# Tokens sorted by expert into 64-slot tiles, in place of four dense experts

### Which function is being tuned?

```python
def _L0_xattn_ref(hidden_states, token_ids, Wg, Wu, Wd):
    B, S, D = (4, 512, 256)
    E = 4
    F = 1024 // E
    VOCAB = 12500
    tokens_per_expert = VOCAB // E
    tid = jnp.clip(token_ids, 0, VOCAB - 1)
    expert_ids = jnp.minimum(tid // tokens_per_expert, E - 1)
    out = jnp.zeros_like(hidden_states)
    for e in range(E):
        g = jax.nn.silu(jnp.einsum('bsd,fd->bsf', hidden_states, Wg[e]))
        u = jnp.einsum('bsd,fd->bsf', hidden_states, Wu[e])
        y = jnp.einsum('bsf,df->bsd', g * u, Wd[e])
        out = jnp.where((expert_ids == e)[..., None], y, out)
    return out
...
x = _layernorm(x + _L0_attn_ref(x, ...), axis=-1)
x = _layernorm(x + _L0_xattn_ref(x, itok_BxS_13_99985, ctx_2048, ctx_2048, ctx_2048), axis=-1)
x = _layernorm(x + _L0_ffn_ref(x, ...), axis=-1)
```

### What was edited?

A plan is made once for all batches: each token's expert from its id, its rank within the expert by a matmul with a triangle of ones, the first tile of each expert, the token's slot, and the expert of each tile. With 64 slots a tile and at most one part-filled tile per expert, seven tiles per batch always suffice. Per batch, a one-hot matrix (`put`) gathers the normed tokens into 448 slots, the tiles run two side by side on columns 0 to 63 and 64 to 127 of TensorE, in fp32 with one pass of weights, and a second one-hot matrix (`back`) scatters the results. Each tile's weights are fetched by SyncE from an address that it reads from the plan, into a ring of 14 buffers. The routing product on GpSimd, the split expert weights and the `fill` and `warm` matmuls are gone. `ORDER` is now one flat list per engine over all four batches, and the shared banks are four. The end of TensorE's list stands here for the lists.

```diff
+TS = 64
+NTILE = S // TS + E - 1
+SLOTS = NTILE * TS
+TPG = P // TS
+NGRP = -(-SLOTS // P)
+GROUPS = ((0, 1), (2, 3))
+RING = 14
...
+        ("expert", 2, 1), ("attnt", 3, 0), ("attnt", 3, 1), ("up", 1, 0), ("hidt", 2, 0), ("wo", 3, 0),
+        ("hidt", 2, 1), ("down", 2, 0), ("down", 2, 1), ("wo", 3, 1), ("scatter", 2, 0), ("scatter", 2, 1),
+        ("ffn", 1, 0), ("ffn", 1, 1), ("gather", 3, 0), ("gather", 3, 1), ("x2t", 2, 0), ("x2t", 2, 1),
+        ("expert", 3, 0), ("expert", 3, 1), ("up", 2, 0), ("hidt", 3, 0), ("gate", 2, 0), ("gate", 2, 1),
+        ("hidt", 3, 1), ("down", 3, 0), ("down", 3, 1), ("ffn", 2, 0), ("ffn", 2, 1), ("scatter", 3, 0),
+        ("scatter", 3, 1), ("x2t", 3, 0), ("x2t", 3, 1), ("gate", 3, 0), ("gate", 3, 1), ("up", 3, 0),
+        ("ffn", 3, 0), ("ffn", 3, 1),
...
-SHARED = 3
+SHARED = 4
...
+        def by_tiles(pe, ps, b, lhs, grps):
+            for n, grp in enumerate(grps):
+                for k in range(ND):
+                    for t in range(tile_rows(grp) // TS):
+                        j = TPG * grp + t
+                        last = pe.matmul(ps[TS * t:TS * (t + 1), n * D:(n + 1) * D],
+                                         lhs[:, k, TS * j:TS * (j + 1)], w_ex[:, (NTILE * b + j) % RING, k, :],
+                                         start=(k == 0), stop=(k == ND - 1), tile_position=(0, TS * t))
+            return last
...
+                elif name == "fetch_ex":
+                    sp.wait_ge(s["plan_done"], PLANNED)
+                    last_use = NTILE * b + i - RING
+                    if last_use >= 0:
+                        used_in, at = divmod(last_use, NTILE)
+                        sp.wait_ge(s["down_mm"], 2 * used_in + (1 if at // TPG in GROUPS[0] else 2))
+                    e = sp.value_load(tile_expert[0:1, b, i:i + 1], min_val=0, max_val=E - 1)
+                    load(w_ex[:, (NTILE * b + i) % RING, :, :],
+                         a["w_ex"][bass.ds(e, 1), :, :].rearrange("o p (k f) -> p (o k) f", k=ND),
+                         ld_ex[c])
...
+                elif name == "gather":
+                    ps = take_shared(pe, step)
+                    pe.wait_ge(s["put_done"], b + 1)
+                    pe.wait_ge(s["x1_done"], NT * (b + 1))
+                    for t in range(NT):
+                        last = pe.matmul(ps[:, 0:SLOTS], x1[:, t, i * P:(i + 1) * P], put[:, t, :],
+                                         start=(t == 0), stop=(t == NT - 1))
                 elif name == "expert":
                     ps = take_shared(pe, step)
-                    pe.wait_ge(s["w_lo"], i + 1)
-                    for t in range(NT):
-                        wait_shared(pe, ("x1t", b, t))
-                    for m in range(ND):
-                        cols = slice(m * P, (m + 1) * P)
-                        last = three_pass(pe, ps[:, m * S:(m + 1) * S],
...
+                    for k in range(ND):
+                        wait_shared(pe, ("gather", b, k))
+                    pe.wait_ge(ld_ex[c], 16 * NTILE * (b // 2 + 1))
+                    by_tiles(pe, ps, b, xg, GROUPS[i]).then_inc(s["gate_mm"], 1)
+                elif name == "hidt":
+                    ps = take_shared(pe, step)
+                    pe.wait_ge(s["hid_done"], 2 * b + i + 1)
+                    wide = 0
+                    for k in range(ND):
+                        for grp in GROUPS[i]:
+                            n = tile_rows(grp)
+                            last = pe.transpose(ps[:, wide:wide + n], hid[0:n, grp, k * P:(k + 1) * P],
+                                                ident[0:n, 0:n])
+                            wide += n
...
                 elif name == "down":
...
+                    by_tiles(pe, ps, b, hid_t, GROUPS[i]).then_inc(s["down_mm"], 1)
+                elif name == "scatter":
...
+                    for grp in range(NGRP):
+                        n = tile_rows(grp)
+                        last = pe.matmul(ps[:, 0:D], back[0:n, grp, i * P:(i + 1) * P], y_ex[0:n, grp, :],
+                                         start=(grp == 0), stop=(grp == NGRP - 1))
...
+                elif name == "xg":
...
+                    act.activation(xg[:, i, :], ps[:, 0:SLOTS], ACT.Copy).then_inc(read, 1)
...
+                elif name == "put":
...
+                    for t in range(NT):
+                        last = dve.tensor_scalar(put[:, t, :], places, slot[:, t, b:b + 1], None, ALU.is_equal)
+                    last.then_inc(s["put_done"], 1)
+                elif name == "back":
...
+                    for grp in range(NGRP):
+                        last = dve.tensor_scalar(back[:, grp, :], slot_row[:, b, :], rows_at[:, grp:grp + 1], 0.5,
+                                                 ALU.is_equal, ALU.mult)
...
-                elif name == "route":
...
-                    for k in range(ND):
-                        last = pool.tensor_tensor(sq[:, n % 2, k, :], sq[:, n % 2, k, :],
-                                                  route[:, i, b * S:(b + 1) * S], ALU.mult)
```

More of the change, by code:

```diff
@@ L145 @@
 }
-ONCE = ("w_high", "w_low", "routing")
 def steps(engine):
[L151 to L156, removed]
-SHARED = 3
-SHARED_USES = {"project": 1, "maxrow": 1, "pv": 1, "heads": 1, "attnt": 1, "wo": 1, "x1t": 1, "expert": 1, "x2t": 1,
-               "up": 1, "gate": 1, "ffn": 1}
+    yield from ORDER[engine]
@@ L165, in shared_use @@
+SHARED = 4
+SHARED_USES = {"rank": 1, "slots": 1, "project": 1, "maxrow": 1, "pv": 1, "heads": 1, "attnt": 1, "wo": 1, "gather": 1, "expert": 1,
+               "hidt": 1, "down": 1, "scatter": 1, "x2t": 1, "up": 1, "gate": 1, "ffn": 1}
 def shared_use():
@@ L209, in decoder_layer @@
         half_power = sb("half_power", [P, NT])
-        route = sb("route", [P, E, B * S], BF16)
+        tok = sb("tok", [P, NT, B], I32)
+        plan = sb("plan", [P, SLOTS + NGRP])
+        places, rows_at = plan[:, 0:SLOTS], plan[:, SLOTS:]
+        at_least = sb("at_least", [P, NT, E + 1, B])
+        member = sb("member", [P, NT, E, B], BF16)
+        n_up, n_tiles = sb("n_up", [P, E, B], I32), sb("n_tiles", [P, E, B], I32)
+        first_tile = sb("first_tile", [P, E, B])
+        spot, own_spot = sb("spot", [P, NT, E, B]), sb("own_spot", [P, NT, E, B])
+        slot = sb("slot", [P, NT, B])
+        slot_row = sb("slot_row", [P, B, S])
+        reached = sb("reached", [1, E - 1, B, NTILE])
+        two_reached = sb("two_reached", [1, B, NTILE])
+        tile_expert = sb("tile_expert", [1, B, NTILE], I32)
+        put = sb("put", [P, NT, SLOTS])
+        back = sb("back", [P, NGRP, S])
         x_bo = sb("x_bo", [P, B * NT, D])
@@ L232, in decoder_layer @@
         x1, x2 = sb("x1", [P, NT, D]), sb("x2", [P, NT, D])
[L233 removed]
+        xg = sb("xg", [P, ND, SLOTS])
         x2t_hi, x2t_lo = sb("x2t_hi", [P, ND, S], F32R), sb("x2t_lo", [P, ND, S], F32R)
[L235 to L237 removed]
+        th, sq, hid = (sb(n, [P, NGRP, D]) for n in ("th", "sq", "hid"))
+        hid_t = xg
+        y_ex = th
         up_t = sb("up_t", [P, ND, S])
@@ L262, in decoder_layer @@
         s = {n: sem(n) for n in names}
-        z_done, stats_done, mv_done, veps_done, rstd_done = (
-            [sem(f"{n}{k}") for k in range(3)] for n in ("z_done", "stats_done", "mv_done", "veps_done", "rstd_done"))
+        stats_done, mv_done, veps_done, rstd_done = (
+            [sem(f"{n}{k}") for k in range(3)] for n in ("stats_done", "mv_done", "veps_done", "rstd_done"))
         moved = [[sem(f"moved{i}_{c}") for c in range(2)] for i in range(3)]
@@ L269, in decoder_layer @@
         shared_read = [sem(f"shared_read{i}") for i in range(SHARED)]
-        late_weights = [(w_ex[:, :, e, :], w_ex_hi[:, :, e, :], w_ex_lo[:, :, e, :]) for e in range(E)]
-        late_weights += [(w_up[:, :, :], w_up_hi[:, :, :], w_up_lo[:, :, :]),
-                         (w_gx[:, :, :], w_gx_hi[:, :, :], w_gx_lo[:, :, :])]
+        late_weights = [(w_up, w_up_hi[:, :, :], w_up_lo[:, :, :]),
+                        (w_gx, w_gx_hi[:, :, :], w_gx_lo[:, :, :])]
         MOVED = 16 * NPART
@@ L309, in xt_low, with tile_rows, even_blocks @@
                               ALU.subtract).then_inc(signal, 1)
+        def tile_rows(grp):
+            return min(P, SLOTS - grp * P)
+        def even_blocks(grps):
+            if tile_rows(grps[0]) == tile_rows(grps[-1]):
+                return ((tile_rows(grps[0]), slice(grps[0], grps[-1] + 1), 0, len(grps)),)
+            return tuple((tile_rows(grp), slice(grp, grp + 1), n, 1) for n, grp in enumerate(grps))
+        def by_tiles(pe, ps, b, lhs, grps):
[7 more added lines that the diff above has]
+            return last
         def wait_xt_lo(eng, b):
@@ L341, in _ @@
             load(xt[:, :, 1, :], xt_view[:, :, 1, :], ld_xt[1])
+            load(masks[:, :], a["masks"], ld["mask"])
+            load(ident[:, :], a["ident"], ld["mask"])
+            load(plan[:, :], a["plan"], ld["tok"])
```

(168 more changed lines are left out.)

363 lines of the change are left out of this document (218 added, 145 removed), and 7 rows, old and new, of the table ORDER.

### What did one profiled run look like?

The page is one execution under the profiler, slowest core; times in us unless marked ns, Lnnn a source line. Parts: engine busy times, 40 slices in busy tenths (PEclk is TensorE's granted clock), DMA queues, the critical chain, the costliest instruction groups (busy, mean ns, idle before and its releaser), DMA issues.

```text
span 184.2 us, 3177 instructions
## 1 busy us (share of the span) xinstructions
PE 158.8 (86%) x1020; PEld 120.6 (65%) x1020; DVE 135.2 (73%) x311; ACT 79.9 (43%) x174; POOL 96.7 (53%) x148
## 2 busy tenths in 40 slices
PE   6638978697968899899999999999999889997860
PEld 2418535463545798648889884689984579985850
DVE  1496899699799998896988595677366678465562
ACT  4312221496853847225565532567751424510220
POOL 7022107148974786966438563474894531953002
PEclk9996999999999999999999999999999999999798
DMA  5747343359912001021200000100001000010001
GB/s 153 249 171 218 85 123 77 109 143 268 255 36 73 0 14 34 0 68 50 61 0 4 0 0 8 50 4 0 2 11 50 2 0 0 4 39 18 0 0 59
DMA packets 15696, 11.22 MB, mean 61 GB/s; under 512 B 2176, under 2 KB 15168, under 8 KB 15680
## 3 DMA queue, kind: packets, MB, share of 16 engines
q1 hardware_dynamic: 15536, 10.50, 20.0%
q0 software_dynamic: 144, 0.52, 0.7%
HBM read 6.01 MB, written 1.05 MB: 38 GB/s over the span
## 4 chain that ended last, share of the span: by engine, by line
PE 33%; POOL 12%; issue 11%; DVE 9%; ACT 3%; POOLq 0%; DVEq 0%; ACTq 0%
POOL sq L938 6%; PE down_ps L537 5%; PE shared L298 4%; PE shared L300 4%; PE shared L299 4%; PE shared L480 3%; PE shared L504 3%; POOL rstd L897 3%; PE sc_ps L469 3%; PE shared L567 2%; DVE hid L819 2%; POOL probs L925 2%; PE shared L512 2%; PE max_ps L441 1%; POOL veps L892 1%
## 5 line engine op out<-in xcount | busy, mean ns | idle before, releaser
L775 DVE TENSOR_REDUCE mx<-max_ps 128x2 f32<-128x512 f32 (+1 forms) x48 | 31.6, 682 | 3.9 <-PE max_ps L441 3.6
L582 ACT ACTIVATE probs<-sc_ps 128x512 f32<-128x512 f32 x48 | 27.4, 598 | 12.2 <-PE sc_ps L469 12.0
L925 POOL TENSOR_SCALAR_AFFINE_SELECT probs<-probs 128x512 f32<-128x512 f32 x32 | 21.5, 687 | 20.2 <-ACT probs L582 20.1
L537 PE MATMUL down_ps<-w_ex,hid 128*128 128x256 f32 x128 | 29.9, 381 | 1.1 <-DVE hid L819 1.1
L537 PEld LDWEIGHTS down_ps<-w_ex,hid 128*128 128x128 f32 x128 | 23.8, 190 | 5.3 <-DVE hid L819 2.2
L938 POOL TENSOR_TENSOR sq<-sq,route 128x256 f32<-128x256 f32 x32 | 23.5, 757 | 5.9 <-ACT sq L651 5.1
L892 POOL TENSOR_SCALAR veps<-mv 128x1 f32<-128x1 f32 x24 | 6.4, 266 | 34.6 <-DVE mv L681 34.0
L819 DVE SCALAR_TENSOR_TENSOR hid<-th,sq 128x512 f32<-128x512 f32 x16 | 14.7, 920 | 9.2 <-POOL sq L938 8.5
L298 PE MATMUL shared<-x1t_hi,w_ex_hi 128*128 128x256 f32 x64 | 19.4, 304 | 0.0
L441 PE MATMUL max_ps<-k_st,q_st 96*128 96x128 bf16 (+1 forms) x128 | 18.2, 245 | 0.0
L299 PE MATMUL shared<-x1t_lo,w_ex_hi 128*128 128x256 f32 x64 | 18.0, 282 | 0.0
(11 more groups left out here) (102 smaller groups left out, 356.6 us busy)
## 6 DMA issues: line engine op xcount, KB each, us to landing
q_st<-qk_parts SPq DMA_DIRECT2D x48, 64.0 KB, 2.6
xt<-in_x_t SPq DMA_DIRECT2D x4, 256.0 KB, 3.2
w_ex<-in_w_ex SPq DMA_DIRECT2D x1, 1024.0 KB, 12.9
x_bo<-in_x SPq DMA_DIRECT2D x1, 1024.0 KB, 5.6
out<-y_out SPq DMA_DIRECT2D x8, 128.0 KB, 1.8
k_st<-qk_parts SPq DMA_DIRECT2D x24, 32.0 KB, 3.2
hid<-in_tok POOLq DMA_DIRECT2D x1, 512.0 KB, 7.6
tabs<-in_tabs SPq DMA_DIRECT2D x1, 385.5 KB, 4.8
```

What stands on the lines that cost most here:

```text
L537: last = pe.matmul(down_ps[:, t, :], hid[:, n % 2, k, t * P:(t + 1) * P], w_ex[:, k, i, :], start=(i == 0 and k == 0 and t == 0), stop=(i ...
L582: act.activation(probs[:, i, :], sc_ps[n % 2][:, :], ACT.Exp, scale=SCALE)\
L775: dve.tensor_reduce(mx[:, c, int(u > 0), h:h + nh], max_ps[n % 2][:, :].rearrange("p (h k) -> p h k", h=nh), AX.X, ALU.max).then_inc(s["ma ...
L925: pool.affine_select(out=block_p, in_=block_p, compare_op=ALU.is_ge, fill=0.0, base=0, pattern=[[0, R], [1, P]], channel_multiplier=-1)\
```

### How fast was the old version?

| | before |
|---|---|
| time, median of 3 runs | 185.67 us (183.04 to 187.44) |
| span of the profiled execution | 184.2 us |
| TensorE matmul (PE), busy | 158.8 us (86%) |
| TensorE weight load (PEld), busy | 120.6 us (65%) |
| VectorE (DVE), busy | 135.2 us (73%) |
| GpSimd (POOL), busy | 96.7 us (53%) |
| ScalarE (ACT), busy | 79.9 us (43%) |
| DMA, moved | 11.22 MB |

### What did the forecast say?

TensorE was taken to set the pace: 85 us of dense expert work leave and 62 us come, so 185.7 - 23 = 163 us, plus 2 us of end hand-offs, 165 us, range 152 to 182; VectorE's floor about 150 us.

### Faster or slower?

Run time went up by 7.3%.

| | before | after |
|---|---|---|
| time, median | 184.64 us (4 runs) | 197.66 us (196.60 to 198.78, 4 runs) |
| ratio to before | | 1.0731, 95% interval 1.0629 to 1.0833 |
| span of the profiled execution | 184.2 us | 195.6 us |
| PE busy | 158.8 us | 172.0 us |
| DVE busy | 135.2 us | 131.6 us |

The account below looks back on a forecast made before the run.

Parts of the forecast that it names:

- TensorE sets the pace in the middle of the kernel: Between 80 and 100 us TensorE is busy for all 20 us at full granted clock, VectorE for 16.7 us.
- The new stages: Four sorted stages on TensorE: expert and down 30 us, gather 13, scatter 15, more transposes and plan about 4; 62 in all.
- The work that goes: Dense experts on TensorE: 55.4 us of three-pass projections and 29.9 us of down projections, 85.3 us of 158.8.
- 23 us of relief: TensorE in the expert stages: 85 us leave, 62 us come, nearly all the relief inside the full stretch.
- One us of TensorE relief is one us of time: The 23 us taken off TensorE come off the kernel's time in full: 185.7 - 23 = 163 us.
- VectorE keeps its 135 us: VectorE's work hardly changes, so it becomes the fullest engine and sets a floor of about 150 us with start and tail.
- The 28 fetches are hidden: Expert weights fetched 28 times, 3.2 us per 256 KB, 90 us of transfers, hidden if they run ahead.
- The rival in the forecast: Eviction hand-offs between sorted stages and a shared fetch queue stall some 6 us a batch, ending near 188 us; slower: 0.11.
- the forecast's sum: Whole kernel: 185.7 us less 23 us of TensorE relief, plus 2 us for longer hand-offs at the end: 165 us.
- the plan itself: Priced together with more transposes at about 4 us of added TensorE work.

### Why was the prediction wrong?

The forecast was 165 us, and the kernel took 197.7 us. The main cause of the loss: the sorted stages give TensorE more work than the dense experts did, about 10 us (62.6 us against 52.5, counted by steps, the time from the start of one record to the start of the next), in a stretch of a hundred microseconds in which TensorE has no idle time (busy for 99.97 of the 100 us from 60 to 160). Three runs show that this work is paid for: 10.4 us of matmuls with unused results, added to the dense kernel's expert stages, made it 9.4 us slower (194.4 us); the sorted kernel with its scatter alone in one pass in place of fp32, 10.1 us less by steps, fell from 197.7 to 189.7 us (in its profiled execution 1.9 us of that came ahead of the first scatter); and with gather and scatter both in one pass it fell to 185.2 us, the time of the kernel before. The last run took more off TensorE (15.7 us of busy time) than the change had added.

Point by point:

- TensorE sets the pace in the middle of the kernel: right, before and after (busy for all 20 us from 80 to 100 us in both).
- The new stages: expert and down 30 us, gather 13 us, scatter 15 us, a few us of transposes. Right in size: 28.8, 12.1 and 15.4 us by steps. The two column tiles of a pair do run together: 28 records of a stage take 3.60 us, 0.129 us each, where an fp32 record of full width takes 0.216 us.
- The work that goes, 19.4 + 18.0 + 18.0 = 55.4 us for the three-pass projections: this step failed. The three numbers are busy times of three groups whose records alternate and overlap. A record is 0.28 us long and the next starts after 0.12 us, so 192 records cost 23 us. The Trainium skill (Perfetto Trace Analysis, the note at its head) calls matmul busy time a bad metric for how close a kernel comes to its limit, because matmuls are pipelined; the 0.28 us records at 0.12 us steps are such an overlap. The forecast summed 85 us that go and 62 us that come to 23 us of relief; by steps it is 52.5 us that go and 62.6 us that come, 10 us of burden.
- In other words, fewer multiplications did not make less TensorE time. The dense projections ran as three passes at 0.12 us for 256 columns; the tiles, the gather and the scatter run in fp32 at 2 records of 0.216 us, 3.6 times one pass. The Trainium skill (FP8 and Floating Point Precision, TensorE Precision Notes) gives four passes for true fp32; the 3.6 measured here is a little less. Side by side, the tiles bring expert and down from 51 to 29 us by steps, a gain of 22 us; gather and scatter, which the dense kernel lacks, cost 27.5 us, and the rest of the 10 us is transposes and slot rows.
- One us of TensorE relief is one us of time: not so for the kernel before. With only the first of the three passes in its dense projections, about 15 us less by steps, it gained 2.0 us. So even a true relief of 23 us need not have given 23 us.
- VectorE keeps its 135 us: right (131.6), but it did not become the fullest engine, since TensorE got fuller.
- The 28 fetches are hidden: they land in 2.9 us each (median), and the list of waits has no wait of TensorE for them among its longest.
- The rival in the forecast, 6 us of stalls a batch in the hand-offs and 188 us in all, had the right direction for the wrong reason, and was 10 us short: between 60 and 160 us TensorE does not stall at all (99.97 us busy).
- The `fill` and `warm` matmuls do not appear in the forecast's sum. Without them the kernel before takes 189.4 us in place of 185.4, and its granted clock between 20 and 40 us is 0.59, the 1.2 GHz level for most of that stretch, where it was 1.00 (2.4 GHz).

What stays open is the rest of the loss, some 3 to 4 us beside the TensorE work. The traces point to the stretch ahead of 60 us (the kernel before, then after: stretch, length; busy us of PE, PEld, DVE, ACT, POOL; clock, DMA):

```profile
0.00:60.00 60.00, 45.91 (x277) 28.61 (x277) 47.92 (x95) 26.10 (x56) 27.55 (x38) 0.97 0.53 151
```

```profile
0.00:60.00 60.00, 45.05 (x236) 28.02 (x236) 46.19 (x97) 21.50 (x44) 23.88 (x33) 0.77 0.47 129
```

TensorE is busy for 45 to 46 of the 60 us in both, but at a clock of 0.97 before and 0.77 after. Behind 60 us it is busy for 158.8 - 45.9 = 112.9 us before and 172.0 - 45.1 = 127.0 us after. These 14 us are the 10 us of added work and, by an estimate from these numbers, some 4 us that the changed kernel had not got done by 60 us; it also stood idle there for 2.7 us less, so the profiled execution is 11.4 us longer. Two causes are at hand, and neither is shown. One is the lower clock: the 4.0 us that the dense kernel loses without its filling matmuls would fill the gap (9.4 + 4.0 = 13.4, measured 13.0). But the sorted kernel did not gain from having eight of them back (197.6 us), where SyncE's moves of the next batch's queries and keys end at 35.7 us either way and the clock falls again from 40 us on. The other is the plan itself, which the forecast priced only on TensorE: on VectorE it takes from 49.6 to 56.3 us, the chain that ended last runs through it, and TensorE waits 1.27 us for its end. No run left the plan out or lifted these limits together.

### What carries over to other kernels?

Cost a group of matmuls by the step from one start to the next in a full stretch, not by its busy time, above all where several lines alternate; check the sum of the groups against the engine's total, which counts overlap once. Where TensorE sets the pace, a sorted form pays only if its gather, scatter and tiles together take fewer steps than the dense form: here fp32 one-hot products of 27.5 us ate a gain of 22 us. And when a change removes matmuls that fill idle time, look at the granted clock: here it fell from 1.00 to 0.59 over 20 us and the dense kernel lost 4.0 us.

### What did the runs show of the hardware that was not expected?

- Adding and removing are not symmetric: 10.4 us of TensorE work added to the dense kernel cost 9.4 us, about 15 us removed from it gave 2.0 us.
- One pass over split operands steps at 0.12 us per record in the projections and at 0.165 us on average in the scatter, for the same 256 columns. In the trace the four records of such a scatter start at 88.43, 88.74, 88.85 and 89.06 us, the next matmul at 89.37 us. Between the second and the third the step is 0.12 us here too; it is 0.21 us ahead of the last one, which uses 64 partitions and not 128, and 0.31 us behind it and behind the first one, which starts 0.03 us after the bf16 matmul ahead of it and lies partly beside it. So the mean is higher where the form of the work changes. The fp32 scatter shows it too: 0.31 to 0.32 us before and behind each of its two records of 64 partitions, 0.216 us between the others.
- VectorE's plan, on arrays of at most 84 elements a partition, is one chain from 49.5 to 56.5 us. GpSimd was busy for all of 50 to 55 us; whether that slows the plan was not tested. Single operations of it take up to 1.2 us (timeline of VectorE in the changed kernel):

```profile
49.73 0.59 DVE L954 TENSOR_SCALAR n_tiles<-n_up 128x16 int32<-128x16 int32 x1
50.36 2.56 DVE L958 TENSOR_TENSOR first_tile<-first_tile,n_tiles 128x4 f32<-128x4 f32 x3
...
53.71 1.18 DVE L966 TENSOR_TENSOR two_reached<-reached 1x28 f32<-1x28 f32 x1
```
